# A four-stage attention kernel: stacked score operands copied within SBUF instead of through a memory scratch

**Profile.** How to read it: one execution, slowest core, us unless ns; L and a number is a source line. 1 busy time by engine, 2 the same in 40 slices (tenths; PEclk the granted TensorE clock), 3 DMA queues, 4 the chain that set the end, 5 groups by cost and what they waited for, 6 DMA issues and landing times.

```text
span 1839.7 us, 34463 instructions
## 1 busy us (share of the span) xinstructions
PE 1708.9 (93%) x11793; PEld 1399.4 (76%) x11793; DVE 1041.1 (57%) x2905; ACT 946.5 (51%) x2459; POOL 288.7 (16%) x254
## 2 busy tenths in 40 slices
PE   4999999989999999999989999999997599999997
PEld 4777777768888888899877777777775478788875
DVE  5666666754432322234457788778776466666663
ACT  3666666564222223222346777767765256665563
POOL 3111111330421211010000011011111411111100
PEclk9999999999999999999989999999999799999999
DMA  7555555653110103124654444455433445555542
GB/s 243 180 179 185 183 183 183 195 172 120 46 52 29 40 32 118 46 92 160 222 167 131 131 124 95 129 146 147 110 77 109 130 152 155 171 160 160 160 145 80
DMA packets 129442, 245.42 MB, mean 133 GB/s; under 512 B 12653, under 2 KB 47946, under 8 KB 125258
## 3 DMA queue, kind: packets, MB, share of 16 engines
q1 hardware_dynamic: 129354, 244.25, 43.0%
HBM read 170.74 MB, written 73.47 MB: 133 GB/s over the span
## 4 chain that ended last, share of the span: by engine, by line
PE 80%; DVE 10%; ACT 5%; issue 3%; DMA 1%; POOL 1%; SPq 0%; DVEq 0%; ACTq 0%; POOLq 0%
PE ps L1146 13%; PE ps L1021 13%; PE ps L1081 12%; PE ps L1558 9%; PE ps L1541 9%; PE ps L1116 7%; PE ps L1180 4%; PE ps L1947 2%; PE ps L1909 2%; ACT l_Pb L721 2%; PE ps L1000 2%; DVE l_E L779 1%; DVE l_negmax L895 1%; PE ps L1930 1%; PE ps L1232 1%
## 5 line engine op out<-in xcount | busy, mean ns | idle before, releaser
L724 ACT ACTIVATE l_Pb<-ps,l_negmax 128x256 f32<-128x256 f32 x512 | 235.6, 473 | 221.5 <-DVE l_negmax L895 221.5
L870 DVE COPY l_PTb<-ps 128x512 f32<-128x512 f32 x256 | 176.2, 688 | 271.6 <-PE ps L1146 271.2
L1146 PEld LDWEIGHTS ps<-ident,l_Pb 128*128 128x128 f32 x2048 | 227.9, 144 | 107.2 <-issue 94.4
L1146 PE MATMUL ps<-ident,l_Pb 128*128 128x128 f32 x2048 | 288.3, 285 | 2.0 <-DVE l_PTb L870 1.0
L721 ACT ACTIVATE l_Pb<-l_Pb,l_negmax 128x256 f32<-128x256 f32 x512 | 218.3, 497 | 105.6 <-DVE l_negmax L890 105.2
L1021 PE MATMUL ps<-l_xT,l_wq 128*128 128x256 f32 x1152 | 215.3, 308 | 17.3 <-DVE l_xT L763 7.6
L709 ACT ACTIVATE l_PTb<-ps 128x512 f32<-128x512 f32 x256 | 151.5, 592 | 73.9 <-PE ps L1146 71.7
L1021 PEld LDWEIGHTS ps<-l_xT,l_wq 128*128 128x128 f32 x1152 | 166.2, 197 | 30.1 <-DVE l_E L779 13.0
L890 DVE CUSTOM_DVE_ANT_0 l_Pb<-ps,l_maskN 128x256 f32<-128x256 f32 x512 | 186.9, 419 | 0.3 <-issue 0.2
L1558 PE MATMUL ps<-mlp_w,mlp_gT 128*128 128x512 f32 x768 | 186.9, 391 | 0.0
L1541 PE MATMUL ps<-mlp_xT,mlp_w 128*128 128x512 f32 x768 | 183.5, 390 | 0.0
(11 more groups left out here) (182 smaller groups left out, 2408.7 us busy)
## 6 DMA issues: line engine op xcount, KB each, us to landing
split<-l_E SPq DMA_DIRECT2D x64, 512.0 KB, 2.6
l_st<-split SPq DMA_DIRECT2D x128, 256.0 KB
l_st<-split SPq DMA_DIRECT2D x128, 128.0 KB
hidden<-l_xo SPq DMA_DIRECT2D x24, 512.0 KB, 3.4
l_xin<-hidden SPq DMA_DIRECT2D x24, 512.0 KB, 4.5
l_xres<-hidden SPq DMA_DIRECT2D x24, 512.0 KB, 4.9
l_qst<-split SPq DMA_DIRECT2D x96, 128.0 KB, 3.6
l_cin<-in_ctx SPq DMA_DIRECT2D x16, 512.0 KB, 6.9
```

Source lines behind the costliest of these rows:

```text
L724: last = nc.scalar.activation(Pb[:, t, h], ps[:, B_A + t, (h % 2) * S:(h % 2 + 1) * S], ACT.Exp, bias=negmax[:, t, h:h + 1], accum_out=sum ...
L870: nc.vector.tensor_copy(PTb[:, sp_[1] % 2, 1, 2 * p:2 * p + 2, :], ps[:, B_PT + 1, :].rearrange("p (h s) -> p h s", h=2)).then_inc(sem["dv ...
L1146: last = nc.tensor.transpose(ps[:, B_PT + kt, hh * S + t * P:hh * S + (t + 1) * P], Pb[:, t, 2 * p + hh, kt * P:(kt + 1) * P], ident[:])
```

**Old kernel.**

| what | value |
|---|---|
| median of 3 runs | 1837.09 us (1836.71 to 1840.97) |
| profiled execution | 1841.49 us, span 1839.7 us |
| TensorE matmul (PE) | 1708.9 us busy, 93% of the span |
| TensorE weight load (PEld) | 1399.4 us, 76% |
| VectorE (DVE) | 1041.1 us, 57% |
| ScalarE (ACT) | 946.5 us, 51% |
| GpSimd (POOL) | 288.7 us, 16% |
| hardware DMA queue | 244.25 MB, 43.0% of 16 engines' span |
| chain that ended last | PE 80%, DVE 10%, ACT 5%, issue 3%, DMA 1% |

**Task.**

```python
def _L0_xattn_ref(...):                      # first stage
    x = layer_norm(hidden_states, ln1_w, ln1_b)
    q = (x @ q_w + q_b).reshape(B, LQ, H, HD).transpose(0, 2, 1, 3)
    k = (encoder_hidden_states @ k_w + k_b).reshape(B, LK, H, HD).transpose(0, 2, 1, 3)
    v = (encoder_hidden_states @ v_w + v_b).reshape(B, LK, H, HD).transpose(0, 2, 1, 3)
    scores = jnp.einsum('bhqd,bhkd->bhqk', q, k) * scale
    scores = jnp.where(mask, scores, mask_value)
    attn = jax.nn.softmax(scores, axis=-1)
    out = jnp.einsum('bhqk,bhkd->bhqd', attn, v)
    hidden = out.transpose(0, 2, 1, 3).reshape(B, LQ, D) @ cproj_w + cproj_b + residual
    y = gelu(layer_norm(hidden, ln2_w, ln2_b) @ fc_w + fc_b)
    return hidden + y @ proj_w + proj_b
# then a single-head attention (second stage), a grouped attention with 32 heads of 16 (third stage)
def _L3_xattn_ref(...):                      # fourth stage
    a = _layer_norm(audio_kv, ln_gamma, ln_beta)
    Q, K, V = hidden_states @ Wq.T, a @ Wk.T, a @ Wv.T      # 16 heads of 32 each
    scores = jnp.einsum('bhtd,bhsd->bhts', Q, K) * scale
    attn = jax.nn.softmax(jnp.where(mask, scores, -jnp.inf), axis=-1)
    out = jnp.einsum('bhts,bhsd->bhtd', attn, V)
    return hidden_states + jnp.tanh(gate) * (out.transpose(0, 2, 1, 3).reshape(B, Tt, D) @ Wo.T)
```

**Patch.** For the two stages with 16 heads, the store to memory is gone, and so is the wait for it. Instead each of the four heads gets three transfers from E straight to st, each with 32 partitions as source and 32 as destination. The transfer of the mask now comes first in the step, and so does the wait for the scores of the batch before. ScalarE, before it writes E again, waits for all transfers of the step two before (13 of them) instead of for the store. The third stage is as it was.

```diff
--- before.py
+++ after.py
@@ -344,7 +344,7 @@
     def stage_of(j, n):
         return stages[j % NST][:, 0:KC * n].rearrange("p (k n) -> p k n", k=KC)
 
-    n_reads = 6 if GQA else 5
+    n_reads = 6 if GQA else 3 * HS + 1
 
     def split_context(sp, name, dst, n):
         sp.dma_start(dst[:].bitcast(F32), L["c_split"][bass.ds(n * P, P)].rearrange("p (h k s) -> p h k s", h=2, k=KC)
@@ -399,10 +399,19 @@
     def stack_step(sp, v, vf, vb, B, g):
 
         par = g % 2
+        if not GQA:
+            if v == 0 and g == 0:
+                sp.wait_ge(c["mask_stored"], 32)
+            if B:
+
+                since(sp, "pe_a", unit(vb, g, UNITS))
+            sp.dma_start(st[3 * HD:3 * HD + 1, g, :, 1, :].bitcast(F32),
+                         L["mask"][bass.ds(vf, 1)].rearrange("b (h t) -> b h t", h=HS)).then_inc(sem[f"stacked{g}"], 16)
         since(sp, "act_e", (vf * STEPS + g) + 1)
         since(sp, "dve_e", (vf * STEPS + g) + 1)
         scr = c["scr"][g]
-        sp.dma_start(scr[:, 0:NE, :], E[:, par].bitcast(F32)).then_inc(sem[f"e_written{par}"], 16)
+        if GQA:
+            sp.dma_start(scr[:, 0:NE, :], E[:, par].bitcast(F32)).then_inc(sem[f"e_written{par}"], 16)
         if GQA and g == 0:
 
             filled = vf * (16 * n_reads)
@@ -411,12 +420,11 @@
             sp.dma_start(c["scrk"], EK[:].bitcast(F32)).then_inc(sem["ek_w"], 16)
             since(sp, "ek_w", vf * 16 + 16)
         written = (vf * 2 + g // 2) * 16 + 16
-        if B:
+        if B and GQA:
 
             since(sp, "pe_a", unit(vb, g, UNITS))
-        since(sp, f"e_written{par}", written)
-        if not GQA and v == 0 and g == 0:
-            sp.wait_ge(c["mask_stored"], 32)
+        if GQA:
+            since(sp, f"e_written{par}", written)
         if GQA and v == 0 and g == 0:
             since(sp, "ones_done", SETS)
         if GQA:
@@ -428,13 +436,11 @@
                 sp.dma_start(kst[pr, g].bitcast(F32), k[jk]).then_inc(sem[f"stacked{g}"], 16)
         else:
 
-            split = scr.rearrange("(h d) j t -> d h j t", d=HD)
-            sp.dma_start(st[0:HD, g, :, 0, :].bitcast(F32), split[:, :, 0, :]).then_inc(sem[f"stacked{g}"], 16)
-            sp.dma_start(st[0:HD, g, :, 1, :].bitcast(F32), split[:, :, 3, :]).then_inc(sem[f"stacked{g}"], 16)
-            sp.dma_start(st[HD:2 * HD, g].bitcast(F32), split[:, :, 0:2, :]).then_inc(sem[f"stacked{g}"], 16)
-            sp.dma_start(st[2 * HD:3 * HD, g].bitcast(F32), split[:, :, 2:4, :]).then_inc(sem[f"stacked{g}"], 16)
-            sp.dma_start(st[3 * HD:3 * HD + 1, g, :, 1, :].bitcast(F32),
-                         L["mask"][bass.ds(vf, 1)].rearrange("b (h t) -> b h t", h=HS)).then_inc(sem[f"stacked{g}"], 16)
+            for h in range(HS):
+                own = slice(h * HD, (h + 1) * HD)
+                sp.dma_start(st[0:HD, g, h].bitcast(F32), E[own, par, 0:4:3, :].bitcast(F32)).then_inc(sem[f"stacked{g}"], 16)
+                sp.dma_start(st[HD:2 * HD, g, h].bitcast(F32), E[own, par, 0:2, :].bitcast(F32)).then_inc(sem[f"stacked{g}"], 16)
+                sp.dma_start(st[2 * HD:3 * HD, g, h].bitcast(F32), E[own, par, 2:4, :].bitcast(F32)).then_inc(sem[f"stacked{g}"], 16)
         if SPLIT and g == 0 and nxt(v):
             since(sp, "pe_qk", vf * STEPS + 1)
             split_context(sp, "c_in", cTk, vf + 1)
@@ -633,7 +639,10 @@
     def high_qk(act, vf, g):
 
         since(act, "pe_qk", (vf * STEPS + g) + 1)
-        since(act, f"e_written{g % 2}", (vf * 2 + g // 2) * 16)
+        if GQA:
+            since(act, f"e_written{g % 2}", (vf * 2 + g // 2) * 16)
+        else:
+            since(act, f"stacked{(g + 2) % STEPS}", (vf + g // 2) * (16 * n_reads))
         kcol = None if L["kcol"] is None else L["kcol"] + (0 if GQA else g)
         kbias = None if kcol is None else c["cols"][:, kcol:kcol + 1]
         qbias = None if L["qcol"] is None else c["cols"][:, L["qcol"] + g:L["qcol"] + g + 1]
@@ -1243,7 +1252,7 @@
                  **{n: STEPS for n in ("pe_qk", "act_e", "dve_e", "pe_pv", "act_ot", "dve_rc")},
                  **{n: STEPS * UNITS for n in ("pe_a", "dve_max", "act_exp", "pe_pt")},
                  **{n: STEPS * NPAIR for n in ("act_pt", "dve_pt")},
-                 **{f"e_written{i}": STEPS // 2 * 16 for i in range(2)}, **{f"stacked{g}": 16 * n_reads for g in range(STEPS)}}
+                 **{f"e_written{i}": STEPS // 2 * 16 if GQA else 0 for i in range(2)}, **{f"stacked{g}": 16 * n_reads for g in range(STEPS)}}
     ph.total = {**{n: NB * k for n, k in per_batch.items()},
                 **{f"w_in{i}": 16 * len(range(i, 4, NST)) for i in range(3)}, "w_hi": 4 * KC, "w_lo": 4 * KC, "ones_done": SETS,
                 "row_in": 16 * len(late), "norm_in": 16 * len(early), "pe_T": count(NB + 2), "dve_T": count(NB + 2),
```

**Forecast.** The prediction took TensorE to bound both changed stages, with net 0 on the steady path and at the fourth stage's fill. Taking 1 us off 1837 for less traffic gave 1836 us, range 1829 to 1846.

**After the run.** The edit hardly moved the run time (+0.2%).

In nine runs of each on one chip the changed kernel took 1843.46 us (1841.08 to 1846.69) and the kernel before 1840.06 us (1836.71 to 1841.23): ratio 1.002, interval 1.0011 to 1.003. It is slower by 3.4 us of the medians, a fifth of a per cent, and clear of noise. The profiled execution of the changed kernel took 1842.03 us, with a span of 1840.3 us.

The account below looks back on a forecast made before the run.

Parts of the forecast that it names:

- no change by 0.3%: Whole kernel: time within 0.3% of before, chance 0.68; faster by over 0.3% had 0.15, slower by over 0.3% had 0.17.
- The operands aren't waited for in the steady steps: First and fourth stages: TensorE is busy, copies land near 211, 4 to 5 us before scores at 216.03; net 0.
- ScalarE's new wait: Steady steps: ScalarE waits for copies of two steps before, about 10 us after they should have landed; no cost.
- A copy issues in 0.43 us: SyncE, each step: twelve copies at about 0.43 us take 5.2 us, about 5.8 us of a 10 us step taken.
- At the fourth stage's fill the second step's copies are issued by 1452 us: Fourth stage's fill: issued before the store held by GpSimd until 1456.96, so TensorE's 16.63 us wait stays; net 0.
- Less traffic takes off 1 us: Where TensorE sat idle for issue: less traffic could shave a few tenths; 1 us taken off 1837.
- The named way to slower: Small copies issue or land late, scores wait 1 us in each of 16 batches: 1853 us; slower by over 0.3%, chance 0.17.

**Why the prediction was wrong.**

The prediction was 1836 us, range 1829 to 1846, no change by 0.3% as the likeliest, with a lean to faster by 1 us. The time, 1843.46 us, lay in the range and the change within 0.3%, but the sign was wrong: 3.4 us slower, interval 0.11% to 0.3%, which is 2.0 to 5.5 us.

**Main cause: SyncE's issue time at the start of the fourth stage.** The fill is the first two steps of the stage's first batch. Twelve copies and a mask for each of them, one step behind the other, hold SyncE until 1456.81 us, while the rows for the third stage's last store are ready at 1454.45. Store, next x load and next context load are issued 2.4 us late, VectorE waits for that context before it finishes the last weights, and TensorE's wait before its first scores goes from 16.63 to 19.03 us. With those two steps alone copied on the chip, all else as before, the kernel took 1.0016 of before (1.0007 to 1.0025) and TensorE waited 19.22 us there; with every step copied but those two it took 1.0005 (0.9996 to 1.0014) and waited 16.67 us. With all the copies kept and only SyncE's order changed, store and loads ahead of the second step's copies, it took 1840.06 us and waited 17.72 us, where the changed kernel on the same chip took 1843.42 and waited 19.09. The kernel before took 1837.87 there: that order still leaves 1.0011 (1.0001 to 1.0021), and the context load, now beside the copies, landed in 6.6 us where it took 5.9.

**The operands aren't waited for in the steady steps: right.** It was argued from 115.77 of 120 us of busy TensorE, and from scores that start without a wait. After the change it is 115.77 us again, and in the step read the last copy is issued 5.8 us ahead of its scores. ScalarE's new wait, for the copies of two steps before, was to cost nothing either, and no wait of ScalarE for them stands in the profile of the changed kernel.

**A copy issues in 0.43 us: wrong, and the step that failed.** The price was that of three of the four reads of a step, 128 and 256 KB from memory (the first takes 0.30 to 0.33 us); a copy of 64 KB from SBUF to SBUF took 0.59 to 0.69 us. Twelve cost 7.8 us a step, not 5.2, and with the mask 8.5, not 5.8. In steady steps of 10 us there was room for either.

**At the fourth stage's fill the second step's copies are issued by 1452 us, ahead of the store's rows at 1457, so nothing moves: wrong.** They were issued by 1456.81, and the rows were ready at 1454.45 in that execution. This follows from the price: at 0.43 us and 0.05 between issues, the two steps' 26 issues would take 12.5 us from 1438.4 and end near 1450.9 (an estimate), 3.5 us ahead of the rows; they took 18.4 us and missed them. One of the 26 was 1.91 us long: without its extra 1.3 us the store would still have been 1.1 us late. Such a long issue stands in the first fill step of all four profiles with the fill copied in this order (1.91, 1.33, 2.09 and 1.45 us), and the store came 2.4, 1.9, 2.6 and 2.2 us late. So 1.1 to 1.3 us of the delay is the usual price, and 0.7 to 1.5 us a single long issue, whose cause no run shows. At 0.43 us a copy even that issue would have left the copies ahead of the rows. The forecast named this very wait and what held it, but priced the queue in front with the issue of another kind of transfer.

**Less traffic takes off 1 us: not shown.** The changed kernel moved 33.5 MB less, and the kernel with 62 of 64 steps copied was not clearly faster or slower (0.9996 to 1.0014).

**The named way to slower was late scores in every batch, at 16 us or more: it happened once.** In the first batch of the first stage the steps' copies follow one another on SyncE without a gap, and TensorE waited once for them, 1.0 us (1.1 in the second profile of the changed kernel). With the change in the first stage alone the kernel took 1.0007 (0.9998 to 1.0016), which fits that 1 us but doesn't prove it. That 2.4 and 1.0 us add up to the 3.4 us of the medians proves nothing either, with an interval of 2.0 to 5.5 us. On the second chip the changed kernel lost 5.5 us of the medians (1843.42 against 1837.87), which is more; of that difference no run shows the place.

**What to carry to other kernels.**

A transfer has a price on the queue that issues it, apart from its bytes and its flight: before one transfer is split into several, multiply the issue time of the nearest like transfer by their number, and look at what stands behind them in that engine's program, at the fills and seams above all, where steps come without gaps. A stage that has slack in every steady step can still lose at its first. When an engine waits at a seam, look through the named releaser to what that engine's own program had in front, here a load for the next batch that the weights didn't need.

The Trainium skill, in "DMA: Bandwidth & Descriptors", section "Rules for kernel authors", advises merging many small transfers and says that under 64 KB one pays mostly overhead. The copies here are of exactly 64 KB, at that bound, and a cost of theirs showed on the issuing engine, 0.59 to 0.69 us each. The same page of the Trainium skill, section "Issuing engines are not separate DMA queues", says that starting transfers from several engines saves only the time to initiate them, usually small beside the transfer. Here that time, 26 issues in 18.4 us at the fill, is what made the store late; a second issuing engine wasn't tried.

**What the runs showed of the hardware.**

- Issue time on SyncE didn't go by bytes (medians): 0.30 us for the first of two reads of 128 KB from memory to 32 partitions and 0.43 us for the second, 0.43 us for a read of 256 KB, and 0.59 us (two parts next to each other) or 0.63 us (two parts apart) for a copy of 64 KB from 32 partitions to 32. What in the copy makes it dearer was not taken apart.
- Single issues took far longer, in both kernels: up to 1.82 us for a read in the kernel before, up to 1.91 us for a copy in the changed one, and 2.09 us in the kernel with the two fill steps alone copied.
- The context load of 512 KB landed in 5.3 to 5.9 us with SyncE's copies issued ahead of it (four profiles), and in 6.6 us with the copies issued behind it and running beside it (one profile).
